# Filler products at seven waits of TensorE, and a later place for the own rows at the end of the first FFN

### What is the reference?

```python
x = x + tanh(g_xattn[0]) * L0_xattn(ctx, layernorm(x), W, b)
x = x + tanh(g_ffn[0]) * L0_ffn(layernorm(x), ...)      # rms(rms(dense) + rms(moe))
...
def L1_xattn(q, latent_kv, Wq, Wkv_expand, Wout):        # q = layernorm(x)
    qh, kh, vh = heads(q @ Wq.T), heads(k), heads(v)     # 16 heads of 16
    attn = softmax(where(causal, qh @ kh.T / 4, min))
    return (attn @ vh) @ Wout.T
...
def L1_ffn(hidden, ...):
    q, k = rope(h @ Wq), rope(h @ Wk); v = h @ Wv        # 32 and 4 heads of 128
    x = hidden + softmax(q @ k.T / sqrt(128)) @ v @ Wo
    return x + moe(rmsnorm(x)) + shared(rmsnorm(x))
```

### What was edited?

At the end of f0 the transposes of step 15 and the down product of step 14 come ahead of the transposes of the own tile's normalised rows (`rows_of_cross(OWN)`), not behind them. Ten filler products stand ahead of those rows, and six ahead of the own tile's queries. The fillers of slots 2 and 3 of the cross attention go from 4 and 3 to 8 and 12. Ten new ones stand ahead of `rows_of_self(OWN)`, nine ahead of the transposes of the first pair's probabilities, nine between the transposes of the last two pairs, and six ahead of the last quad's output product. That is 63 more, 144 in all.

```diff
--- before.py
+++ after.py
@@ -152,7 +152,8 @@
     xsc xnm xex xrc xpn xtr xphi xplo xpv xohi xolo xout
     k_mm v_mm q_mm rope_v q_sum k_sum rope_hi rope_lo v_hi v_lo q_tr q_hi q_lo
     sc nm ex rc pn ptr phi plo pv ohi olo wo_mm res_ready final_ready""".split()
-BUSY_ROWS, BUSY_PRODUCTS, BUSY_CROSS, BUSY_SELF, BUSY_OTHER, BUSY_MIXTURE, BUSY_ROUTER = 36, 6, (4, 5, 4, 3), 4, 3, 10, 6
+BUSY_ROWS, BUSY_PRODUCTS, BUSY_CROSS, BUSY_SELF, BUSY_OTHER, BUSY_MIXTURE, BUSY_ROUTER = 36, 6, (4, 5, 8, 12), 4, 3, 10, 6
+BUSY_LAST, BUSY_QUERY, BUSY_OUT, BUSY_FIRST, BUSY_PAIR, BUSY_QUAD = 10, 6, 10, 9, 9, 6
 TABLES = 2 * S + 2 * P + XB + 5 * KT + 2
 ON_ALL = 5 + E0 + E1 + 3 * H
 def flamingo_kernel(nc, a, out):
@@ -664,7 +665,7 @@
             pe.wait_ge(s["normed"], T)
             norm_transposes(6, range(T), n)
             keep_busy(BUSY_PRODUCTS, 7)
-            def ffn(ph, rows_of, accumulator, beside=None):
+            def ffn(ph, rows_of, accumulator, beside=None, after=None):
                 steps = FFN[ph]
                 hid = HIDDEN[ph]
                 def gate_up(i):
@@ -722,7 +723,11 @@
                     if 0 <= i - 1 < len(steps):
                         hidden_t(i - 1)
                     if i >= 2:
+                        if after and i > len(steps):
+                            after(i)
                         down(i - 2)
+                    if after and i == len(steps):
+                        after(i)
             def rows_of_f0(i):
                 if i in (2 * T, MOE0_FIRST):
                     pe.wait_ge(s["xt_lo"], XT_MOE0 if i > 2 * T else XT_DENSE)
@@ -768,11 +773,14 @@
                     context_products(i - XKV_AT)
                 if i == XKV_AT + XKV_ROUNDS:
                     pe.wait_ge(s["xkv_lo"], XKV_ROUNDS)
+            def after_f0(i):
                 if i == F0_STEPS:
+                    keep_busy(BUSY_LAST, 0)
                     rows_of_cross(OWN)
-                if i == F0_STEPS + 1:
+                else:
+                    keep_busy(BUSY_QUERY, 0)
                     cross_queries(OWN)
-            ffn("f0", rows_of_f0, sums_of_f0, beside_f0)
+            ffn("f0", rows_of_f0, sums_of_f0, beside_f0, after_f0)
             def heads_out(t):
                 pe.wait_ge(s["xolo"], 1 if t == OWN else T)
                 wait_split(pe, "xo")
@@ -831,6 +839,7 @@
                 norm_transposes(SELF_ROWS[t], (t,), n)
             keep_busy(BUSY_SELF, 0)
             heads_out(1 - OWN)
+            keep_busy(BUSY_OUT, 0)
             rows_of_self(OWN)
             def keys(i):
                 j = CHUNK["k"]
@@ -932,6 +941,10 @@
                 if slot < PAIRS:
                     scores(slot)
                 for p in pairs_at(slot, LAG_T):
+                    if p == 0:
+                        keep_busy(BUSY_FIRST, 4)
+                    if p == PAIRS - 1:
+                        keep_busy(BUSY_PAIR, 0)
                     probabilities_t(p)
                 stage(Q_AT, queries, slot)
                 stage(QT_AT, query_transposes, slot)
@@ -942,6 +955,8 @@
                     stage(PV_AT, weighted_values, slot)
                 else:
                     stage(PV_AT, weighted_values, slot)
+                    if slot == S_SLOTS.stop - 1:
+                        keep_busy(BUSY_QUAD, 3)
                     stage(WO_AT, quad_out, slot)
             keep_busy(BUSY_MIXTURE, 3)
             pe.wait_ge(s["normed"], 3 * T + 1)
```

### What does the profiler show before the change?

One profiled execution on the slowest core, in us unless ns is written; L12 is line 12 of the kernel. 1 busy time (PEld: TensorE's weight loads), 2 busy tenths in 40 slices (PEclk: granted clock), 3 DMA queues, 4 the chain that ended last, 5 costly groups with the idle time before them and its releaser, 6 DMA issues.

```text
span 258.6 us, 3951 instructions; the slowest of 8 cores (253.4 to 258.6 us)
## 1 busy us (share of the span) xinstructions
PE 220.9 (85%) x1307; PEld 182.7 (71%) x1307; DVE 174.3 (67%) x404; ACT 148.6 (57%) x364; POOL 113.5 (44%) x92
## 2 busy tenths in 40 slices
PE   1898987898499698999699987799996787999995
PEld 0553765787386697998587866689985655777784
DVE  2733789767649669345577999898885436486562
ACT  2417793356447567742406689488894645666821
POOL 5110043504503956931451799877773500505410
PEclk9999999999689799558989999999997999999999
DMA  4999954103646002000200491253412089940000
GB/s 94 265 356 333 335 159 153 64 3 125 220 141 243 4 3 82 0 0 3 81 0 0 161 333 58 62 185 95 151 22 100 0 267 302 347 185 1 0 0 23
DMA packets 8996, 32.05 MB, mean 124 GB/s; under 512 B 2320, under 2 KB 2832, under 8 KB 8976
## 3 DMA queue, kind: packets, MB, share of 16 engines
q1 hardware_dynamic: 8976, 31.79, 37.3%
HBM read 31.66 MB, written 0.13 MB: 123 GB/s over the span
## 4 chain that ended last, share of the span: by engine, by line
PE 56%; DVE 19%; POOL 9%; issue 7%; ACT 7%; DMA 1%; SPq 0%; ACTq 0%; DVEq 0%; POOLq 0%
PE banks L627 29%; PE banks L684 4%; PE banks L632 4%; PE banks L631 4%; DVE w_raw_r L1000 3%; POOL work L388 3%; PE banks L635 3%; PE banks L807 3%; ACT w_hi L415 3%; POOL work L380 2%; PE banks L701 2%; POOL w_raw_r L338 2%; PE banks L709 2%; PE banks L890 2%; DVE work_r L1205 1%
## 5 line engine op out<-in xcount | busy, mean ns | idle before, releaser
L338 POOL TENSOR_TENSOR w_raw_r<-w_raw,w_hi 128x512 fp32r<-128x512 f32 (+4 forms) x30 | 46.1, 1539 | 23.5 <-ACT w_hi L415 23.5
L404 ACT ACTIVATE work_r<-banks 128x512 fp32r<-128x512 f32 x51 | 30.0, 599 | 31.3 <-PE banks L890 11.1
L415 ACT ACTIVATE w_hi<-w_raw 128x768 fp32r<-128x768 f32 (+4 forms) x49 | 45.9, 942 | 0.0
L1000 DVE TENSOR_TENSOR w_raw_r<-w_raw,w_hi 128x768 fp32r<-128x768 f32 (+2 forms) x27 | 32.6, 1219 | 2.1 <-ACT w_hi L415 1.7
L331 POOL TENSOR_TENSOR st<-st,neg_half 128x1 f32<-128x1 f32 (+1 forms) x14 | 7.9, 567 | 48.8 <-DVE st L965 48.8
L469 ACT ACTIVATE silu_out<-banks 128x256 f32<-128x256 f32 (+1 forms) x33 | 12.4, 380 | 29.0 <-PE banks L627 19.6
L627 PE MATMUL banks<-work_r 128*128 128x256 f32 (+1 forms) x144 | 28.2, 333 | 0.6 <-DVE work_r L1305 0.6
L631 PE MATMUL banks<-work_r 128*128 128x128 f32 (+1 forms) x80 | 26.7, 357 | 0.0
L1099 DVE SCALAR_TENSOR_TENSOR hidden<-silu_out,wexp,banks 128x128 f32<-128x128 f32 x48 | 14.5, 343 | 15.7 <-ACT silu_out L469 15.4
L627 PEld LDWEIGHTS banks<-work_r 128*128 128x128 f32 x144 | 22.5, 190 | 2.8 <-DVE work_r L1309 0.9
L632 PE MATMUL banks<-work_r 128*128 128x128 f32 (+1 forms) x80 | 24.0, 323 | 0.0
(11 more groups left out here) (210 smaller groups left out, 612.3 us busy)
## 6 DMA issues: line engine op xcount, KB each, us to landing
w_raw<-in_weights SPq DMA_DIRECT2D x18, 768.0 KB, 7.7
w_raw<-in_weights SPq DMA_DIRECT2D x20, 512.0 KB, 5.3
work<-in_weights SPq DMA_DIRECT2D x6, 768.0 KB, 13.4
w_raw<-in_weights SPq DMA_DIRECT2D x2, 384.0 KB, 14.8
tables<-in_tables SPq DMA_DIRECT2D x1, 576.0 KB, 14.3
on_all<-in_on_all SPq DMA_DIRECT2D x1, 404.0 KB, 9.7
x<-in_x SPq DMA_DIRECT2D x1, 256.0 KB, 4.5
work<-in_ctx SPq DMA_DIRECT2D x1, 128.0 KB, 2.2
```

Source lines behind the costliest of these rows:

```text
L338: ins = pool.tensor_tensor(part(j, 1)[:, c], raw_chunk(j)[:, c], f32(part(j, 0))[:, c], ALU.subtract)
L404: act.activation(dst, src, ACT.Copy, scale=scale).then_inc(done, 1)
L415: ins = act.activation(part(j, 0)[:, c], raw_chunk(j)[:, c], ACT.Copy)
L1000: ins = dve.tensor_tensor(part(j, 1)[:, c], raw_chunk(j)[:, c], f32(part(j, 0))[:, c], ALU.subtract)
```

### How fast was the old version?

| | us |
|---|---|
| time, median of 3 | 262.03 (261.9 to 266.79) |
| the profiled execution: its own time | 260.5 |
| its span, slowest core (core 3) | 258.6 |
| spans of all cores | 253.4 to 258.6 |
| mean granted TensorE clock, core 0 / core 3 | 0.973 / 0.939 |

### What was expected?

TensorE, with its clock falling after gaps, was taken to bound much of the kernel. Clock gains of 1 to 3 us against delays of 1 to 3 us gave likeliest 260.8 us, range 255.5 to 264.5 us.

### What happened to the run time?

Run time went up by 1.5%.

The changed kernel takes 266.0 us where the kernel before takes 262.0: the ratio is 1.0153, 95% interval 1.0109 to 1.0196. It is slower by 1.5%, and outside the forecast range of 255.5 to 264.5 us.

What follows compares the result with a forecast made beforehand.

Steps and rivals of the forecast that it cites:

- The clock is what there is to win.: Whole kernel: TensorE's clock falls to 1.2 GHz after gaps; regaining it at four places on the slowest cores gives -1 to -3 us.
- End of the first FFN: End of f0: down product, transposes and ten fillers delay own rows 2 to 4 us; queries regain 1.5 to 2.
- Slots 2 and 3 of the cross attention: 13 more fillers, 2.1 us, fit TensorE's 2.15 us wait at 84 us; a dip behind it goes, gain 1 us.
- The long stretch: Half clock at 104 us, behind an unfilled gap at 101 us: expected to stay; a quarter chance of losing it, 4-5 us.
- Ahead of the self attention's rows: Before the self attention's own rows: ten fillers delay the other tile's rows about 1 us; the 128 us dip goes, 1.2 us.
- The fillers forecast as hidden: At the first pair, hidden behind GpSimd, and at the last quad: no delay claimed.
- Last two pairs: Nine fillers stand behind the 2.35 us gap and push the output product about 1 us, partly repaid by a shorter dip.
- The other side: End of f0 and last pairs: fillers wholly at half clock, long stretch stays: over 4 us delay, 265.5 us; slower-by-over-2% chance 0.08.

### Why was the prediction wrong?

**The main cause.** The change is slower by 4 us because the ten fillers (products that nothing reads) ahead of the transposes of the own tile's rows, at the end of the first FFN, do two things. They delay the cross attention by about 2 us, and they move its one long pause, 1.23 us in which TensorE waits, to a place where on about half of the cores the clock drops to 1.2 GHz right behind it, for 17 us. With those ten taken out alone, the kernel takes 257.0 to 258.0 us (ratio 0.974 to the kernel before, interval 0.958 to 0.990), and 2 of 28 cores drop; with them it takes 266.0, and 18 of 32 do. With sixteen in place of ten it takes 260.8 to 261.3 us, and 1 of 28 drops. A core that drops ends 7 us behind its neighbours, and the slowest of eight is the metric, so every run of the changed kernel pays: measured once more, beside the kernel with sixteen and on the same chip, it took 265.7 to 266.3 us, and 17 of 44 cores dropped. The ten are not the only way there: the 13 fillers of slots 2 and 3 of the cross attention, put alone into the kernel before, also brought the drop, on 16 of 32 cores by their spans, and for 17 us on the two that were profiled. But with these 13 kept and the ten gone, the change is a gain, of 1 to 4% by the interval above.

**"The clock is what there is to win."** Right in part. In the profile before, the spans are 253.4 to 258.6 us, and the core with 253.4 is the one without the long stretch at half clock in the cross attention. But the delays were more than the clock gave back: in the changed kernel's profile even the cores that kept their clock there end at 256.0 to 257.4 us. The sum had -1 to -3 us from the clock against +1 to +3 of delay; from slowest core to slowest core, the two delays at the end of the first FFN and between the last pairs alone are 4.8 us, and only 0.9 came back further on.

**End of the first FFN: own rows 2 to 4 us later, half taken back, net 0.5 to 2 us.** This is the first term that was mis-sized. The clock was at half, as forecast, and each filler took 0.32 us until it came back. The transposes of the own rows came 4.2 us later (57.1 us behind the first rows' transposes where it was 52.9), the queries at full clock gave back 1.6, and the first scores came 2.7 us later. The signs were right, the sizes too low.

The Trainium skill (TensorE: Matmul & The Clock Gate, section "Wait — 56ns, not 53.3ns?") says that back-to-back products start one column per cycle of the clock apart, plus 2.5 ns at the full clock. By that rule 384 columns are 320 ns or 162 ns, an estimate; the trace agrees, with ten in 1.80 us at full clock and starts 0.32 us apart at half.

**Slots 2 and 3 of the cross attention: 13 more fillers, 2.1 us, fit the wait, a dip goes, gain 1 us.** The fit was right: with these fillers alone in the kernel before, the best core ends at 250.4 us (252.6 before), and in the changed kernel the window at 88 us reads 1.00 where it was 0.67. The same edit alone also has the long stretch at 17.1 us where it was 10.2 to 13.7, with cores that drop at 262.5 us. That term was not in the sum.

**The long stretch follows a pause that no filler fills, "so I expect it to stay".** This is the step that failed. The stretch stayed, and behind that very pause, but to take it as fixed, and as something that the change could only remove, was the mistake: it is 0 or 17 us per core in the changed kernel, set by when the pause comes. All cores have the pause; 13 of 24 profiled cores with the ten fillers lost the clock behind it. Its loss was given a quarter; in each of eight runs of the changed kernel without disturbed cores at least two cores had it, and with the ten fillers out, or six more in, it went from nearly all. What it costs, 6.7 us (45.7 us without, 52.5 with, for the same stretch of work), was put at 4 to 5; in the profile before it cost 5.8 us on the slowest core.

The Trainium skill (the same page, section "What's actually happening", in its Part 1) says that the monitor that grants the clock runs freely and is not started by a kernel, so that the moment of a change depends on where the first product lands in it. The trace agrees: eight cores with one program have the clock back between 72.2 and 75.0 us, and which of them drop follows their distance from that moment.

**Ahead of the self attention's rows: ten fillers, even.** Right: on cores that kept their clock, the other tile's rows came 45.0 us behind the first scores with the 13 fillers of slots 2 and 3 alone, and 45.7 in the changed kernel. The window at 128 us went from 0.57 to 1.00, and the way from there to the last scores took 0.9 us less. The fillers forecast as hidden, at the first pair and the last quad of heads, cost nothing that shows: from the last pair's transposes to the last product it is 58.8 us, 58.9 before.

**Last two pairs: the nine push the output by about 1 us.** The place was right, behind the gap and not in it; the size was not. The clock is down there on all cores of the changed kernel's profile, so on the slowest they take 2.8 us, not 1.5; the last pair came 2.1 us later. Taken out alone they give back 1.6 to 1.8 us per core, and nothing repaid it, as the prediction had hoped.

**The other side.** "265.5 us, if both sets run wholly at half clock while the long stretch stays" is close to what happened, at 266.0, and its condition came true. Part of the fit is luck: the two delays gave 4.8 us where over 4 were named, but the sum also holds 1.5 us more between the first scores and the self attention's rows, most of it from a dearer long stretch, and 0.9 us less behind them. It should have been the likely case: in the profile before, the clock was already down at both places on the slowest core.

### What carries over to other kernels?

A filler helps only inside a wait. Behind a gap it runs at the clock that the gap has left, and each one ahead of work that is ready is delay, here at double price: 0.32 us against 0.16. And where eight cores run the same program, look at the spans of all of them: two groups with nothing between mean an event that a core has or has not. Then shift the work by a microsecond and count the cores again, before the result of one count of fillers is trusted: here 0, 10 and 16 fillers gave 257, 266 and 261 us.

### What was not expected of the hardware?

- A pause of 1.23 us is enough to lose the clock, or is not, by its place. In the profiles with ten fillers, all 13 cores whose first scores came 5.21 to 5.48 us behind the return of the clock dropped, and none of 11 at 4.75 to 4.94 or 5.61 to 5.94. Each of the 13 dropped 0.03 to 0.33 us behind the end of the pause.
- Once down in the cross attention, TensorE stayed at 1.2 GHz for 17.1 us while busy without a break, nearly all of it with products of 128 columns. Why it comes back then, these runs do not settle. The length goes with how soon behind the pause the clock fell, over all eight profiles: 17.1 us on the 15 cores with 0.03 to 0.38 us, 13.7 us on the four with 1.44 to 1.56, and 10.2 us on the four with 1.16 to 1.31. The kernel before has only the last two kinds.
- The place of the pause is shown by counts at 0, 10 and 16 fillers; why cores with the same program differ by up to 3 us in when their clock comes back is not shown.
- Not tried: fillers in the pause itself and in the later slots of the cross attention, the ten fillers without the 13 of slots 2 and 3, and the new order of the last inner rows without any filler.
